# An attention kernel on 8 cores: a step's four context pairs in one block, with the turns of maxima and sums

**Trace summary.** How to read it: one execution, slowest core, us unless ns; L and a number is a source line. 1 busy time by engine, 2 the same in 40 slices (tenths; PEclk the granted TensorE clock), 3 DMA queues, 4 the chain that set the end, 5 groups by cost and what they waited for, 6 DMA issues and landing times.

```text
span 289.0 us, 4571 instructions; the slowest of 8 cores (285.4 to 289.0 us)
## 1 busy us (share of the span) xinstructions
PE 269.4 (93%) x1540; PEld 210.4 (73%) x1540; DVE 218.4 (76%) x623; ACT 159.0 (55%) x386; POOL 156.2 (54%) x113
## 2 busy tenths in 40 slices
PE   7599697999999899999999999999999999999943
PEld 7488475555565556878888888888888888888832
DVE  0855776999867435576887887887887888888685
ACT  1127986887886874563653653653653653553400
POOL 5030437030530454378777778777778777478900
PEclk9799997999999999999999999999999999999987
DMA  7500000001000020211012012012012001002000
GB/s 169 186 3 0 0 0 2 1 2 73 2 0 0 2 74 2 74 73 73 19 57 73 19 58 73 11 63 73 12 63 73 0 3 73 1 2 73 0 0 18
DMA packets 3480, 10.84 MB, mean 37 GB/s; under 512 B 385, under 2 KB 898, under 8 KB 3330
## 3 DMA queue, kind: packets, MB, share of 16 engines
q1 hardware_dynamic: 3168, 10.23, 10.4%
q10 hardware_dynamic: 290, 0.33, 0.6%
HBM read 10.43 MB, written 0.13 MB: 37 GB/s over the span
## 4 chain that ended last, share of the span: by engine, by line
PE 83%; DVE 7%; ACT 6%; DMA 2%; issue 1%; DVEq 0%
PE psum L754 16%; PE psum L756 15%; PE psum L755 15%; PE psum L857 8%; PE psum L920 7%; PE psum L905 6%; PE psum L769 4%; DVE acc L1130 3%; PE psum L818 3%; DMA x_all<-in_x 2%; PE psum L695 2%; ACT q_t L562 2%; PE psum L697 1%; DVE max_pad L1105 1%; ACT q_t L451 1%
## 5 line engine op out<-in xcount | busy, mean ns | idle before, releaser
L576 ACT ACTIVATE prod<-psum,gates 128x128 f32<-128x128 f32 x192 | 54.7, 370 | 51.8 <-PE psum L756 51.8
L1130 DVE SCALAR_TENSOR_TENSOR v_f<-psum,gates,v_f 128x128 f32<-128x128 f32 x256 | 69.6, 342 | 6.5 <-PE psum L756 6.5
L754 PE MATMUL psum<-wv_hi,x_hi 128*128 128x512 f32 x128 | 57.0, 445 | 1.1 <-ACT q_t L562 1.1
L756 PE MATMUL psum<-wv_lo,x_hi 128*128 128x512 f32 x128 | 50.5, 395 | 0.0
L755 PE MATMUL psum<-wv_hi,x_lo 128*128 128x512 f32 x128 | 50.3, 393 | 0.0
L1105 DVE TENSOR_REDUCE max_pad<-psum 128x1 f32<-128x1024 f32 x32 | 38.3, 1215 | 9.5 <-PE psum L769 9.4
L612 ACT ACTIVATE prob<-psum 128x512 f32<-128x512 f32 x64 | 34.6, 597 | 15.3 <-PE psum L920 15.0
L371 POOL TENSOR_TENSOR wv_lo<-raw_v,wv_hi 128x1024 fp32r<-128x1024 f32 x8 | 19.2, 2397 | 38.9 <-ACT wv_hi L542 29.6
L1128 DVE TENSOR_SCALAR v_f<-psum,gates 128x128 f32<-128x128 f32 x64 | 19.5, 347 | 26.2 <-PE psum L756 26.1
L1130 DVE SCALAR_TENSOR_TENSOR acc<-psum,go,acc 128x128 f32<-128x128 f32 x128 | 34.5, 343 | 2.0 <-PE psum L756 2.0
L401 POOL TENSOR_TENSOR part<-prod 128x768 f32<-128x768 f32 x16 | 29.4, 1840 | 11.4 <-ACT prod L576 11.4
(11 more groups left out here) (151 smaller groups left out, 488.5 us busy)
## 6 DMA issues: line engine op xcount, KB each, us to landing
raw_v<-in_wv SPq DMA_DIRECT2D x8, 512.0 KB, 3.2
raw_o<-in_wo SPq DMA_DIRECT2D x8, 512.0 KB, 3.2
wqk_s<-in_wqk SPq DMA_DIRECT2D x1, 1024.0 KB, 9.3
x_all<-in_x SPq DMA_DIRECT2D x2, 256.0 KB, 6.3
w_in_s<-in_w_in ACTq DMA_DIRECT2D x1, 256.0 KB
out<-acc SPq DMA_DIRECT2D x1, 128.0 KB, 1.7
rest_s<-in_rest_in SPq DMA_DIRECT2D x1, 68.5 KB, 6.4
turns_s<-in_turns ACTq DMA_DIRECT2D x1, 64.0 KB, 6.7
```

Source lines behind the costliest of these rows:

```text
L576: ins = act.activation(prod[:, t, e, :], bank[:, e * P:(e + 1) * P], ACT.Copy, scale=gates[:, col:col + 1])
L754: pe.matmul(bank, l_hi, r_hi, start=True, stop=False)
L756: return pe.matmul(bank, l_hi, r_lo, start=False, stop=True)
L1130: ins = dve.scalar_tensor_tensor(out=outs[side], in0=src, scalar=g, in1=outs[side], op0=ALU.mult, op1=ALU.add)
```

**Old kernel.**

- median of 3 runs: 290.97 us (290.75 to 292.12)
- the profiled execution: 290.81 us
- its slowest core's span: 289.0 us
- cores: 285.4 to 289.0 us, granted clock 0.979 to 0.99
- TensorE busy: 269.4 us (93%)
- VectorE busy: 218.4 us (76%)
- ScalarE busy: 159.0 us (55%)
- GpSimd busy: 156.2 us (54%)
- chain that ended last: TensorE 83%, VectorE 7%, ScalarE 6%

**Computes.**

```python
xn = layernorm(x)                              # x: [2, 1024, 128] f32
# first attention: 16 heads of 8, rotary positions, biases, softmax, output projection
a1 = attention(xn, wq, wk, wv, wo, biases)
# second attention: 8 heads of 128, each with 8 value and 8 output experts, 2 chosen per token
gate_v, gate_o = top2_gates(xn, sel_v_w), top2_gates(xn, sel_o_w)   # [B, S, 8, 8]
q, k = einsum('bsd,hpd->bhsp', xn, q_w), einsum('bsd,hpd->bhsp', xn, k_w)
xv = einsum('bsd,hedp->bshep', xn, v_w)
v = einsum('bshep,bshe->bhsp', xv, gate_v)
att = softmax(einsum('bhqp,bhkp->bhqk', q, k) * SCALE)
ctx = einsum('bhqk,bhkp->bqhp', att, v)
a2 = einsum('bshep,hepd->bsd', ctx[:, :, :, None, :] * gate_o[..., None], o_w)
return x + a1 + a2
```

**Change tried.** In steps 0 to 6 the four context pairs (R) stand behind the turn of the maxima, and behind them the turn of this step's own sums (N), which used to stand in the next step. The last step has its two outputs first and then its four context pairs. `sum_last` stands ahead of the first output of head 6 in VectorE's list, since its former neighbour has moved.

```diff
@@ -102,14 +102,14 @@
     n = H2 - 1
     scores, products = [("S", s, k) for k in range(NT // 2)], [("R", s, k) for k in range(NT // 2)]
     if s == 0:
-        post = [("B", NG - 1), ("C",), ("D",)]
+        post = [[("B", NG - 1)], [("C",)], [("D",)]]
     else:
-        post = [("N", s - 1), ("O", s - 1, 0), ("O", s - 1, 1)]
+        post = [[], [("O", s - 1, 0)], [("O", s - 1, 1)]]
     if s == n:
-        return [*scores, post[0], post[1], products[0], post[2], *products[1:]]
+        return [*scores, *post[1], *post[2], *products]
     v01, a0, m0, v23, a1, a2, m1, v45, a3, turn, v67, a4, v67b, a5 = second_layer_order(s + 1)
-    return [v01, scores[0], scores[1], post[0], a0, scores[2], m0, v23, a1, post[1], scores[3], a2, m1, products[0], v45,
-            a3, post[2], turn, products[1], v67, a4, products[2], v67b, a5, products[3]]
+    return [v01, scores[0], scores[1], *post[0], a0, scores[2], m0, v23, a1, *post[1], scores[3], a2, m1, v45, a3,
+            *post[2], turn, *products, ("N", s), v67, a4, v67b, a5]
@@ -1230,9 +1230,9 @@
             for item in items[len(first):]:
+                if item == ("O", H2 - 2, 0):
+                    sum_last()
                 beside([item])
-                if item == ("N", H2 - 2):
-                    sum_last()
```

**Estimate beforehand.** TensorE was taken to set the pace in the second layer's steps. 291.0 + 3.4 (six steps) + 0.9 (last step) = 295.3, lowered to 294.8 us for stall made up; range 292.3 to 297.2.

**Effect.** New time over old: 1.0161, so slower.

The changed kernel takes 296.16 us (median; 294.27 to 296.4) against 290.86 us for the kernel before, run beside it. The ratio is 1.0161, interval 1.0122 to 1.0200.

A forecast was written before the change was run, and what follows sets the result against it.

The forecast's parts named there:

- the old wait: Value matmul behind the first query maxima: 0.38 us instead of 0.23; moving the sums' turn earlier returns about 0.15 us a step.
- Four pairs in a row save nothing: Context pairs on TensorE: each costs its own 0.86 us of streaming, so four in one block save nothing.
- The new wait, 0.72 us: Value pair 4: TensorE stands until VectorE frees the first output half's buffer, values starting about 212.35; 0.72 us lost.
- Net 0.57 us in six steps, 3.4 us: Second layer's steps: larger wait added less wait removed, 0.57 us net, in six steps 3.4 us.
- The last step, 0.9 us: Last step: scores later by a context pair and a turn, 0.86 + 0.22 us, softened on ScalarE; 0.9 us more.
- The total: Whole kernel: sum 295.3 us, said as 294.8 since some stall may be made up; chance 0.86 slower.
- The other side: Stall only 0.2 us a step, removed wait outweighs most, earlier context helps the end: 290.5 us; chances 0.04 faster, 0.10 within 0.5%.

**Why the prediction was right in direction and size, and where it missed.**

The main cause of the slowdown is one new wait of 0.7 us in each of six steps. TensorE comes to value pair 4 (the third value tile pair that VectorE drains) before VectorE has freed its PSUM buffer, which held the first output half. A context pair of 0.86 us used to stand there and cover the wait. With the other parts of the change kept, that pair alone put back gave 291.58 us, and a value tile of ScalarE's, 0.70 us of other work, put there in its stead gave 291.01 us, beside 291.03 us for the kernel before. The same pair moved alone in the kernel before gave 294.47 us. The two kernels without the wait had a period (from the turn of the maxima in one step to that in the next) of 21.60 and 21.61 us, 0.13 to 0.14 us less than the kernel before, since the old wait was gone too; they kept the loss of the last step, about 1 us, and so came out even.

- **Four pairs in a row save nothing.** The prediction read this from the chain of waits, where a lone pair took 0.86 us and the matmul behind it 0.23 us. In the changed kernel 16 matmul records in a row take 3.46 us. Right.
- **The new wait, 0.72 us.** It was worked out from VectorE's end with the output half, the end of the maxima and the 0.32 us from a release to the waiting matmul. The kernel with the pair moved alone has a period of 22.45 us against 21.74: 0.71 us. Right.
- **The old wait, 0.15 us, goes.** The matmul behind the first maxima fell from 0.38 to 0.23 us, and the period of the changed kernel is 0.15 us below that of the kernel with the pair moved alone. Right. The reason given, that the turn of the sums stands earlier, left a condition out: that turn also takes a place in the buffer ring. Moved alone it cost 1.15 us a step and gave 298.52 us, since value pair 6 then waited for the second output half. The four pairs ahead of the turn make its move free.
- **Net 0.57 us in six steps, 3.4 us.** A step grew by 0.56 us, and the steps together by 3.05 us. The difference lies around step 1, where the period grew by only 0.25 us: before the change step 0 had a wait of 0.3 us at value pair 6, and it went too. There a context pair and the value matmul behind it took 1.38 us to the next matmul, elsewhere 1.10 us. The prediction had counted no such wait.
- **The last step, 0.9 us.** This term was wrong in its reason. It held that the last scores come later by a context pair and a turn, and that ScalarE softens this a little. But the context pair stood ahead of those scores in either kernel, only at another place in the step; the delay of VectorE's last sum is the turn's 0.22 us. Time was lost behind it instead, 0.40 us in the sum and 0.31 us in the last outputs, 0.93 us in all. The size agrees by chance. The 0.31 us are no sure part of it: the last outputs took 9.47 us in the median core also in the kernel with one pair moved alone, whose last step is as before the change.
- **The total.** It said 294.8 us, in 292.3 to 297.2; measured were 296.16 us. It took 0.5 us off its sum of 295.3 because some of the stall might be made up; none was. From the first turn of the maxima to the end the median core lost 3.99 us, near the 3.8 forecast. The medians of the kernels' times differ by 5.3 us. Over all runs the median core's span was 286.6 us before and 291.0 us after, 4.4 us more. What remains is not settled: the time is that of the slowest core, and the cores end their unchanged first part anywhere from 102 to 107 us. The ratio's interval, 1.0122 to 1.0200, stands for 3.5 to 5.8 us.
- **The other side**, a stall of 0.2 us a step that the removed wait nearly pays for, did not come: the drain took its 2.16 us as in the trace before.

The longer last sum goes with the new order of the last two steps. It took 4.7 to 4.8 us on every core of the three kernels whose last step has the old order (the kernel before, and those with one pair or the sums' turn moved alone), and GpSimd's split of the output weights began some 0.5 us after its start; it took 5.14 to 5.16 us on every core of the three others, and the split began 2.2 us after its start. Which move shifts GpSimd no run took apart. By the trace, one of the sum's three additions is stretched in every one of them while that split runs. The Trainium skill, "SBUF — State Buffer", section "Who interferes with whom", says that a VectorE instruction with two SBUF inputs contends with a GpSimd instruction that reads SBUF, and that the order of issue decides who blocks. The trace agrees: the stretched addition is the one that started while the split was running, and it ended 0.54 us behind the split before the change and 0.28 us behind it after.

**What to carry to other kernels.**

Before taking work out from between two fills of a PSUM ring, follow the ring: find which fill's buffer the next one takes, when its reader ends, and what stands between. Here 0.86 us of matmuls that looked free to move covered 0.7 us of VectorE's drain, and 0.70 us of other matmuls put there did as well. A small fill counts like a large one: a turn of 0.22 us, put ahead of a value pair, gave that pair another buffer and a wait of 1.3 us. The Trainium skill, "Perfetto Trace Analysis", section "Matmuls", asks that independent matmul groups rotate through PSUM banks so that the drain of one overlaps the next; the runs here agree that this overlap is worth having, as the same work in the same ring took 291.0 or 296.2 us by what stood between two fills.

**What the runs showed of the hardware.**

VectorE's additions of probabilities changed their length with GpSimd's work beside them. Three rows from the timeline of the kernel before, GpSimd's split of the output weights first:

```profile
270.97 3.24 POOL L375 TENSOR_TENSOR wo_lo<-raw_o,wo_hi 128x1024 fp32r<-128x1024 f32 x1
...
272.00 2.75 DVE L1181 TENSOR_TENSOR p_sum<-p_sum 128x512 f32<-128x512 f32 x1
...
274.79 0.43 DVE L1182 TENSOR_TENSOR p_sum<-p_sum 128x256 f32<-128x256 f32 x1
```

The addition of 256 columns took 0.43 us with GpSimd idle, and 2.46 us in the changed kernel, where it started 0.5 us into GpSimd's 2.69 us. The one of 512 columns took 2.75 us beside the split and 1.38 us after the change, where it started 1.0 us into a shorter addition of GpSimd's. One small addition on the last path so grew by 2 us from what GpSimd did at that moment, while the three together grew by 0.4 us.

TensorE's granted clock was lower behind the wait for the last context. In the changed kernel it was 0.51 and 0.50 of full speed, the 1.2 GHz level, from 284.7 to 290.2 us, after 0.41 us of matmuls in the 4.6 us ahead, and each matmul of 512 columns added 0.43 instead of 0.23 us. In the kernel before it was 0.56 from 280 to 283 us and the last ones were back at 0.23 us. From the start of the last outputs to the end the slowest core took 9.93 us instead of 9.13 and the median core 9.53 instead of 9.22; no run took that apart.
